# Second router on unscaled rows in idle score columns, values in the mixture's drain, query rotated first, weights split sooner

## What was changed

The repeated values of the cross attention are multiplied before its rows are transposed, and each batch's rows are transposed and multiplied by the query weights by themselves. The rotated blocks start with a query, and the weights of the next group are split one step earlier on ScalarE and GpSimd. The update and the norm of the second batch move into the first score steps. The second router's logits are taken from rows without their root-mean-square factor, which VectorE applies when it adds the bias; its logits and ranks lie in columns of the score banks that the step does not use, and its steps are moved. The first group's rows are transposed within the attention's loop, the second router's parts lie between the first groups, and ScalarE issues the stores of the experts' results.

```diff
--- before.py
+++ after.py
-            if r == 0:
-                return "k", 0
             if r < 3:
-                return "q", r - 1
+                return (("q", 0), ("k", 0), ("q", 1))[r]
...
-        ROPE_AT = {8 * g + s: 3 * g + 3 + k for g in range(NG - 1) for k, s in enumerate((1, 3, 5))}
+        ROPE_AT = {8 * g + s + (g == 0): 3 * g + 3 + k for g in range(NG - 1) for k, s in enumerate((1, 3, 5))}
...
+            sp.wait_ge(d_s, NQ)
+            for b in range(NB):
+                blocks_in(b)
...
+                if kind == "q" and n % 2 and n // 2 + 1 < NG:
+                    low_group(n // 2 + 1)
...
-            pe.wait_ge(s_xu, 2 * NT)
-            transpose_tokens(s_xn, 2, XN, bank)
-            for b in range(NB):
-                pe.wait_ge(s_xt, 2 * NB + b + 1)
-                pe.matmul(bank[5 + b][:, :], WT[:, 1, :], XT[:, b * 512:(b + 1) * 512], start=True, stop=True)\
-                    .then_inc(c_q, 1)
...
-            for q in range(3):
-                if q == 2:
-                    pe.wait_ge(c_vb, NB + 1)
+            pe.wait_ge(s_cc, 64)
+            for q in range(6):
+                if q >= 2:
+                    pe.wait_ge(c_vb, NB + q - 1)
                 values_repeated(q, bank[q % 2])
+
+            pe.wait_ge(c_vb, NB + 6)
+            for b in range(NB):
+                transpose_tokens(s_xn, 2, XN, bank, [b])
+                pe.wait_ge(s_xt, 2 * NB + b + 1)
+                pe.matmul(bank[5 + b][:, :], WT[:, 1, :], XT[:, b * 512:(b + 1) * 512], start=True, stop=True)\
+                    .then_inc(c_q, 1)
...
-                if u < 3:
-                    pe.wait_ge(c_vb, NB + 3 + u)
-                    values_repeated(3 + u, bank[1])
...
+                if q == SQ_AT + 9:
+                    pe.wait_ge(e_r, CONST1 + 1)
+                if q == SQ_AT + 13:
+                    pe.wait_ge(e_r, CONST1 + CHOSEN1 + 14)
...
+            def tokens_transposed(b, dst):
+                pe.wait_ge(d_x1, b + 1)
+                for i in range(TPB):
+                    mm = pe.transpose(dst[:, i * P:(i + 1) * P], X1[:, b * TPB + i, :], ident[:])
+                mm.then_inc(s_xtp, 1)
...
-            project(NB - 1)
             pe.wait_ge(d_vl, 1)
             for u in range(TPB):
                 values(u)
+            project(NB - 1)
             rope_products(2, 0)
-            pe.wait_ge(s_xu, 3 * NT)
             ropes = 3
             for q in range(NQ + 2 * TPB):
+                if q == SQ_AT + 7:
...
+                    pe.wait_ge(d_m, q - 1)
+                    logits(0)
+                if q == SQ_AT + 11:
+                    pe.wait_ge(d_m, q - 1)
+                    ranks(0)
                 if q < NQ:
                     scores_d(q)
-                if q == 3:
+                if q == SQ_AT + 5:
+                    pe.wait_ge(d_t, 2 * (3 * NG - 5) + 1)
+                    tokens_transposed(0, bank[1])
...
-                if q == SQ_AT + 6:
-                    pe.wait_ge(d_t, 2 * (3 * NG - 5) + 1)
-                    transpose_tokens(s_xr, 1, XR, (bank[1], None), [0])
-                if q == SQ_AT + 9:
-                    pe.wait_ge(d_t, 2 * (3 * NG - 3) + 1)
-                    logits(0)
-                if q == SQ_AT + 14:
+                if q == NQ + T_LAG:
                     pe.wait_ge(d_t, 2 * (3 * NG - 1) + 1)
-                    ranks(0)
+                    blocks_transposed1(0)
...
+            where = where_loaded(0)
+            tokens_transposed(1, bank[0])
+            for q in range(4):
+                pe.wait_ge(e_w[q], LOADS0 + 16 * LOADS[q])
+            up1(0, [0])
+            logits(1)
+            up1(0, [1])
+            blocks_transposed1(1)
+            up1(1)
+            blocks_transposed1(2)
+            hidden_transposed(0)
+            ranks(1)
+            up1(2)
+            blocks_transposed1(3)
+            down1(0)
+            hidden_transposed(1)
...
+                if q in ROPE_AT and ends_group(ROPE_AT[q]):
+                    high_group(rope_block(ROPE_AT[q])[1] // 2 + 1)
...
+                act.wait_ge(e_yo, G + 1)
+                act.dma_start(pairs_of(ys1_dram[G // NG1], GROUP1 * (G % NG1), GROUP1), YO[G % 4]).then_inc(e_ys[G % 4], 16)
...
+            for q in range(6):
+                values_own(q, bank[q % 2])
...
-                    dve.tensor_tensor(GZ[:, us, :], LOGITS1[b][:, b * TPB * E1:(b + 1) * TPB * E1]
-                                      .rearrange("p (u e) -> p u e", e=E1), spread(gate_b[:], 1, TPB), ALU.add)\
-                       .then_inc(e_r, 1)
+                    for i, u in enumerate(us_):
+                        ins = dve.scalar_tensor_tensor(GZ[:, u, :], LOGITS1[b][:, i * E1:(i + 1) * E1], rms[:, u:u + 1],
+                                                       gate_b[:], ALU.mult, ALU.add)
+                    ins.then_inc(e_r, 1)
...
+                if q == 0:
+                    update(NB - 1)
                 if q == 1:
-                    norm_twice(1)
-                if q == 6:
+                    row_means(3, 1)
+                if q == 3:
+                    normalise(3, 1)
+                if q == 5:
+                    norm_again(1)
...
-                for part, step in (("top", 10), ("choice", 11), ("offsets", 15), ("slots", 16), ("owners", 18),
+                for part, step in (("top", 7), ("choice", 9), ("offsets", 11), ("slots", 13), ("owners", 16),
...
-            router1["top"]()
-            router1["choice"]()
...
+                    router1["top"]()
+                    router1["choice"]()
+                    hidden1(2)
+                    hidden_out1(0)
+                    hidden1(3)
                     router1["offsets"]()
-                for g in range(NG1):
+                    router1["slots"]()
+                for g in range(0 if b else 1, NG1):
```

More of the change, by code:

```diff
@@ L297, in flamingo_two_layers @@
         T1, T2 = HC[:, 0:2, :], HC[:, 2:4, :]
-        VS = CE[:].rearrange("p j (i d) -> p (j i) d", d=KD)
+        VS = (CE[:].rearrange("p j (i d) -> p (j i) d", d=KD)[:, 0:TPB, :],
+              VBD[:].rearrange("p b c k -> p (b c k)")[:, 1536:2560].rearrange("p (i d) -> p i d", d=KD))
         sc_flat = SC[:].rearrange("p s k -> p (s k)")
@@ L327, in flamingo_two_layers @@
         V_BANK = (bank[2], bank[3], bank[7], bank[7])
-        ROOTS_AT = 1
+        ROOTS_AT = 2
         SQ_AT = 41
@@ L343, in flamingo_two_layers @@
         vbd = VBD[:].rearrange("p b c k -> p (b c k)")
-        XST = vbd[:, 0:3 * 512].rearrange("p (r k) -> p r k", r=3)
+        XST = [vbd[:, r * 512:(r + 1) * 512] for r in (2, 0, 1)]
         HT = vbd[:, 3 * 512:5 * 512].rearrange("p (r k) -> p r k", r=2)
@@ L525, in flamingo_two_layers @@
         LOADS1, LOADS = 16, (5, 1, 1, 1)
-        LOGITS1 = (bank[1], bank[5])
+        LOGITS1 = (bank[2][:, 0:TPB * E1], bank[5][:, 0:TPB * E1])
+        RANK1 = (LOGITS1[0], bank[5][:, P:P + TPB * E1])
+        COUNT1 = (bank[2][:, 256:256 + E1], bank[5][:, 256:256 + E1])
         CONST1, STEPS1 = 3, 27
@@ L542, in wait_rope_sum, with pairs_of @@
                 eng.wait_ge(d_ts, r + 1 - NDVE)
+        def pairs_of(rows, j0, n):
+            return rows.rearrange("(p j) c -> p j c", j=PAIRS1)[:, j0:j0 + n, :]
         def rows_in(ap):
@@ L642, in _ @@
                     experts_in(19, 27, 1)
+                if r == 17:
+                    sp.wait_ge(d_y, NQ // NB)
+                    experts_in(27, E1, 3)
             sp.wait_ge(d_hi, 3 * NG)
@@ L646, in _ @@
             experts_in(10, 19, 2)
[L647 to L651, removed]
             def blocks_in(b):
@@ L655, in blocks_in @@
                 for q in range(4):
[L656 to L667, removed]
+                    sp.dma_start(XS1[b][q], pairs_of(xs1_dram[b], 8 * q, 8)).then_inc(e_xs[b][q], 16)
+            sp.wait_ge(d_s, NQ)
+            for b in range(NB):
+                blocks_in(b)
             for u in range(0, NT, 2):
@@ L738, in _ @@
             pool.wait_ge(c_ob, 1)
+            pool.wait_ge(s_xn, 3 * NT)
             for u in range(NT):
-                pool.wait_ge(s_xn, 2 * NT + u + 1)
                 pool.tensor_tensor(X[:, u, :], X[:, u, :], ob[:], ALU.add).then_inc(c_xb, 1)
@@ L809, in _ @@
                         pool.wait_ge(d_s, 8 * (n - 1))
+                    if r:
+                        pool.wait_ge(d_lo, r)
                     for q in range(2):
@@ L815, in _ @@
                     pool.wait_ge(d_lo, r + 1)
-                if kind == "q" and n % 2 and n // 2 + 1 < NG:
-                    low_group(n // 2 + 1)
                 if r == ROOTS_AT:
@@ L821, in _ @@
                     square_roots(0)
-                if r in (2, 5):
-                    b = r // 3
+                if r in (2, 8):
+                    b = r // 6
                     pool.wait_ge(s_xn, NT * 3 + TPB * (b + 1))
@@ L1158, in logits @@
                 pe.wait_ge(s_xt, 4 * NB + b + 1)
-                for u in range(b * TPB, (b + 1) * TPB):
```

(153 more changed lines are left out.)

22 lines of the change are left out of this document (5 added, 17 removed).

## The computation

```python
x = x + tanh(g_xattn[0]) * L0_xattn(layernorm(x), ctx)        # one head
x = x + tanh(g_ffn[0])   * L0_moe(layernorm(x))               # 8 experts, top 1
x = x + tanh(g_xattn[1]) * L1_xattn(layernorm(x), ctx)        # 16 heads of 8, 77 context rows
x = x + tanh(g_ffn[1])   * L1_ffn(layernorm(x))
# L1_ffn(x):  16 query heads, 4 key heads of 64, window of 128, 32 experts, top 4
h = rmsnorm(x, attn_norm_w);  q, k, v = split(h @ qkv_w + qkv_b)
q, k = rope(q), rope(k)
x = x + softmax_with_sink(q k^T / 8, window) v @ proj_w + proj_b
h2 = rmsnorm(x, ffn_norm_w)
topv, topi = top_k(h2 @ gate_w + gate_b, 4);  gw = softmax(topv)
return x + sum_k gw_k * (silu(h2 @ Wg[topi_k]) * (h2 @ Wu[topi_k])) @ Wd[topi_k]
```

## The kernel as it stood

| what | value |
|---|---|
| median of 3 runs | 482.64 us (482.63 to 491.12) |
| profiled execution | 486.69 us, span 484.9 us |
| granted TensorE clock, mean | 0.866 |
| TensorE matmul busy | 351.2 us (72%) |
| VectorE busy | 295.9 us (61%) |
| ScalarE busy | 212.2 us (44%) |
| GpSimd busy | 209.9 us (43%) |
| chain that ended last | PE 41%, DVE 18%, issue 15%, POOL 14%, DMA 8% |

### One profiled run, no edit

The page is one execution under the profiler, slowest core; times in us unless marked ns, Lnnn a source line. Parts: engine busy times, 40 slices in busy tenths (PEclk is TensorE's granted clock), DMA queues, the critical chain, the costliest instruction groups (busy, mean ns, idle before and its releaser), DMA issues.

```text
span 484.9 us, 8263 instructions
## 1 busy us (share of the span) xinstructions
PE 351.2 (72%) x2683; PEld 306.0 (63%) x2683; DVE 295.9 (61%) x966; ACT 212.2 (44%) x593; POOL 209.9 (43%) x216
## 2 busy tenths in 40 slices
PE   2850598178989737898988989798885896799200
PEld 2840598047988626798988988787784564466100
DVE  4552121359858599779887898789933662135522
ACT  2220265043444214767776777657553443244200
POOL 4025777460000354636455363634472075174372
PEclk9965699669989876799998999899995999799755
DMA  4871365550050021323537232111535032633321
GB/s 114 329 235 34 95 190 188 189 212 2 0 148 1 0 60 45 77 59 78 153 78 222 64 75 73 45 44 42 178 109 205 23 114 77 231 94 99 102 60 32
DMA packets 30434, 50.62 MB, mean 104 GB/s; under 512 B 6756, under 2 KB 19423, under 8 KB 30313
## 3 DMA queue, kind: packets, MB, share of 16 engines
q1 hardware_dynamic: 25972, 40.29, 27.6%
q0 software_dynamic: 3888, 9.59, 6.6%
q10 hardware_dynamic: 533, 0.22, 0.2%
HBM read 33.81 MB, written 13.55 MB: 98 GB/s over the span
## 4 chain that ended last, share of the span: by engine, by line
PE 41%; DVE 18%; issue 15%; POOL 14%; DMA 8%; ACT 2%; POOLq 1%; SPq 0%; DVEq 0%
PE top L1150 5%; PE mid L1283 5%; POOL xs_dram L835 5%; PE bank L1036 3%; PE mid L1123 2%; DVE BIG L1802 2%; PE mid L1124 2%; PE top L1303 2%; DVE BIG L1798 2%; PE bank L1137 2%; PE bank L1259 2%; PE mid L960 1%; POOL W2L L844 1%; PE top L1191 1%; PE bank L890 1%
## 5 line engine op out<-in xcount | busy, mean ns | idle before, releaser
L1150 PE MATMUL top<-BIG,PTC 128*128 128x64 f32 x448 | 60.6, 277 | 9.4 <-ACT PTC L1474 7.5
L1150 PEld LDWEIGHTS top<-BIG,PTC 128*128 128x128 f32 x448 | 57.3, 198 | 12.7 <-ACT PTC L1474 12.1
L835 POOL DMA_INDIRECT xs_dram<-XR,slot x32 | 32.8, 1026 | 36.1 <-DVE slot L1912 20.0
L800 POOL TENSOR_TENSOR BIG<-BIG 128x512 f32<-128x512 f32 x21 | 26.8, 1274 | 42.3 <-DVE BIG L1802 37.0
L1490 ACT ACTIVATE YT<-YT,nm 128x128 f32<-128x128 f32 (+1 forms) x64 | 28.6, 449 | 20.3 <-DVE nm L1950 20.2
L1283 PE MATMUL mid<-BIG,VBD 128*64 (+1 forms) x256 | 34.5, 414 | 3.9 <-ACT VBD L1518 3.2
L1490 ACT ACTIVATE XNS<-XNS,nm 128x256 f32<-128x256 f32 x64 | 32.1, 506 | 11.2 <-DVE nm L1950 11.2
L693 POOL TENSOR_SCALAR ve<-mv 128x4 f32<-128x4 f32 x8 | 1.8, 230 | 78.7 <-DVE mv L1562 78.6
L1124 PE MATMUL mid<-HL,HH 128*128 128x256 f32 (+1 forms) x128 | 35.4, 297 | 0.0
L812 POOL TENSOR_TENSOR HL<-BIG,W2L 64x512 fp32r<-64x512 f32 x16 | 22.9, 1431 | 24.7 <-ACT W2L L1442 24.2
L1945 DVE CUSTOM_DVE_ANT_0 XNS<-mid,own_head 128x256 f32<-128x256 f32 x64 | 24.5, 419 | 10.2 <-PE mid L1124 10.1
(11 more groups left out here) (343 smaller groups left out, 1029.2 us busy)
## 6 DMA issues: line engine op xcount, KB each, us to landing
ys_dram<-W SPq DMA_DIRECT2D x16, 256.0 KB, 2.6
BIG<-in_L_ffn_packed_dram SPq DMA_DIRECT2D x5, 578.0 KB, 9.1
VTH<-HH SPq DMA_DIRECT2D x16, 128.0 KB, 2.3
VTH<-W2H SPq DMA_DIRECT2D x16, 128.0 KB, 2.4
VTL<-HH SPq DMA_DIRECT2D x16, 128.0 KB, 2.3
VTL<-W2H SPq DMA_DIRECT2D x16, 128.0 KB, 2.3
BIG<-in_L_ffn_packed_dram SPq DMA_DIRECT2D x5, 384.0 KB, 4.2
BIG<-in_L_ffn_packed_dram SPq DMA_DIRECT2D x1, 1728.0 KB, 7.5
```

The costliest lines, as they stand in the source:

```text
L800: pool.tensor_tensor(TS[:, r % 2], T1[:, r % 2], T2[:, r % 2], ALU.add).then_inc(d_ts, 1)
L835: pool.indirect_dma_start(xs1_dram[b], bass.IndirectOffsetOnAxis(ap=slot1[:, u, k:k + 1], axis=0), XR[:, u, :], None, bounds_check=SLOTS1 ...
L1150: mm = pe.matmul(o, PT[:, q % 2, (2 * hd + kb) * P:(2 * hd + kb + 1) * P], VS[:, b * TPB + i - 1 + kb, g * DH:(g + 1) * DH], start=(kb == ...
```

## Expected

The kernel was taken as one long chain through three changed stages. Terms 3.1 + 1.5 + 1.5 + 1 + 4.5 - 0.5 sum to 11.1 us saved, giving 471.5 us, range 465 to 479 us.

## Timing with the edit

The kernel now needs 1.7% more time.

The changed kernel takes 494.1 us (median of 4 runs) beside 485.71 us of the kernel before: ratio 1.0174, 95% interval 1.0111 to 1.0237. Measured once more, it took 493.48 us beside 485.35 us: 1.0152, 1.0110 to 1.0195. It is slower, by less than 2%, and both intervals lie above 1; the forecast was 471.5 us.

What follows compares the result with a forecast made beforehand.

Steps and rivals of the forecast that it cites:

- the second router follows the first scatter's landing: Between the two scatters: the second router follows the first scatter's landing, so the earlier shift should carry through to the end.
- The repeated values leave the cross attention's path: Cross attention: repeated values move into TensorE's idle wait before the normalised rows, taking VectorE and TensorE work off the path, 3.1 us.
- The query made per batch starts the scores sooner: Start of the first scores: rotating each batch's query by itself should start them some 1.5 us sooner, by estimate.
- The query rotated first, and the norm moved into the first score steps: First query stack, 8.2 us of TensorE waiting: copies run beside the key's split, update and statistics load VectorE; 1 us net.
- The weights split sooner: Second layer's attention: of the 2.3 us wait for the weights' low half, 1.5 us counted as saved.
- The first router sooner: First scatter's 6.13 us wait for slots: router's first half comes three score steps sooner; GpSimd's rotation limits the gain to 4.5 us.
- The second half's reordering, and stores issued by ScalarE: Towards the end, after the first scatter: reordering the second half and ScalarE issuing stores take back about 0.5 us.
- the way to the other side: Block transposes ahead of the last projection hold it until the scatter lands: second router 12 us later, 484 us; no separate chance.

## Looking back

### Why the prediction was wrong

The forecast was 11.1 us faster, 471.5 us; the kernel is 1.5 to 1.7% slower than before. The main cause is the place of one short piece of work in TensorE's order. The transposes of the first expert group's scattered rows were put ahead of the attention's last two projections. TensorE reached them early, waited 5.0 us for the scatter to land, and made the projections after it, at half clock. The second router needs those projections' rows: its logits began 10.3 us after the first scatter's landing instead of 1.2, and its slots were ready 27.3 us after it instead of 16.0. With these transposes alone put back behind the projections, the kernel measured 0.9995 of the kernel before instead of 1.0152, which is 0.0157 of 485.35 us: 7.6 us, and with the intervals of the two figures 5 to 10 us.

The step of the forecast that failed is that the second router follows the first scatter's landing, so that whatever comes sooner ahead of it comes sooner at the end. It also needs the last projection, and that came no sooner: it began at 361.67 us before, at 370.52 in the changed kernel, at 361.99 with the transposes put back, and at 362.33 with the split and the values' copy undone as well. Ahead of the landing, too, the sum failed: its terms promised 11.6 us up to there, and the first scatter's rows came 3.8 us sooner.

The Trainium skill ("PSUM — Partial Sum Buffer", section "Engine vs sequencer instructions") states that matrix products complete in program order and that the queues of ScalarE, VectorE and GpSimd are strictly first in, first out. The traces agree: the projections stood behind a 5.0 us wait that they did not need, and ScalarE's copies behind one of 3.27 us.

Point by point:

- *The repeated values leave the cross attention's path: 3.1 us. The query made per batch starts the scores sooner: 1.5 us, an estimate.* The first is right in mechanism and size, the second did not show. Counted from the landing of the mixture's rows (93.11 us, before 93.95), the fourth row tile's products began after 37.9 us instead of 41.2, 3.3 us sooner. The first tile's began after 22.2 us instead of 23.2, and the repeated values that lay ahead of it (0.61 us of VectorE and 0.71 us of TensorE) cover that alone. The seventh tile's products began 5.7 us sooner, and what is beyond 3.3 us is luck: 0.8 us the earlier landing, 1.5 us a clock that stayed at 1.00 from 136 to 144 us where it had fallen to 0.60 before.
- *The query rotated first, and the norm moved into the first score steps: 1 us net.* The gain at the first scores was put too low, and a loss behind them was not priced at all, which makes the sign wrong. The first of the second attention's 64 score steps came 3.0 us sooner on top of those 5.7 (2.5 to 3.7 us in the other traces), but 5.6 us went at steps 9 to 11, which took 11.7 us instead of 6.1. TensorE makes the second batch's values there in two neighbouring steps, and the second pair needs VectorE's copy of the first, which came behind the same step's scores. With that copy one step sooner, the interval from step 10 to 11 fell from 6.06 to 2.52 us (1.81 before), and the kernel measured 1.0019.
- *The weights split sooner: 1.5 us saved.* The opposite. The 2.3 us were gone, but ScalarE, which casts the high half, now reached the cast before the load had come and waited 3.27 us with the probabilities' copy behind it. Steps 30 to 33 took 10.9 us instead of 7.2 (8.0 to 12.4 in the other traces with this order); with the split put back 6.4, and the kernel at 1.0045. I had priced the wait that ends and not asked when its input arrives.
- *The first router sooner: 4.5 us.* Near in size: at step 33 the loop was 1.3 us behind the kernel before, and the slots were ready 4.0 us ahead of it, so 5.3 us came between. But they were to come on top of the terms before, and those were gone by then. The loop paid for it as well: at step 55 it was 5.1 us behind. Ahead of step 54 TensorE waited 3.0 us until VectorE had read the router's ranks out of a score bank, a wait that the kernel before does not have and for which the forecast put nothing.
- *The second half's reordering, and stores issued by ScalarE: 0.5 us lost.* Not settled. From the start of the second router's logits to its slots it took 16.9 us in the changed kernel instead of 14.8, but 14.3 with the first group's transposes put back, so the 2.1 us do not come from the reordering alone. What the stores cost was not tried; the second scatter's rows took 1.7 us longer to return behind them.
- *The second router follows the first landing, so the shift carries through to the end.* This is the step that failed most. The landing came 3.8 us sooner, the second scatter's 8.1 us later. The 11.9 us are 11.2 us from landing to slots, 1.0 us less for the scatter's own transfers, and 1.7 us more until its rows were back. The prediction named this very hold-up as the way to the other side, with 12 us, but gave "slower" 0.04 and kept the full gain for everything else.

With all three waits undone the kernel measured 0.9928 of the kernel before, 3.5 us faster, so what remains of the change is worth a third of the forecast. Its lead at score step 0 in that trace (5.9 us) is down to 1.6 us at step 11, and the last step, 63, begins 0.7 us later than before. Two of TensorE's waits lie on that way, 1.1 us for the low weights between steps 9 and 10 and 2.9 us for the router's ranks ahead of step 54; neither was undone by itself, and what else takes the lead there stays open. The second scatter's rows are back 3.4 us sooner than before (409.95 against 413.31 us), and the span ends 1.7 us sooner.

### What to carry to other kernels

When work is moved to an earlier place in an engine's queue, ask when its inputs arrive and what stands behind it: a piece that waits there holds everything after it, needed or not. Put what waits for a transfer behind the work that some other chain needs. A forecast that sums gains per stage must follow each lead to the next place where engines meet; three holds cost 5.6, 3.7 and 11.9 us in the trace here, and undone together they gave back 10.9 us where singly they gave 19. A lead read from one execution can hold some of the clock's luck, 1.5 us here; other traces of the same order tell it apart.

### What the runs showed of the hardware

A landing time is not a constant of a transfer. The group's 192 KB of weights took 2.6 us in the median of eight loads (below), but the chain of the kernel after has one of 7.11 us (second row), issued right behind a load of two experts' weights and one of eight (third row, 384 KB, and fourth, 1536 KB). It was slow wherever it stood behind these two: 6.7 to 8.4 us in all eight traces, 7.8 us before. That the large loads cause it was not tried by itself:

```profile
W<-in_qkv_w_groups_dram SPq DMA_DIRECT2D x8, 192.0 KB, 2.6
```

```profile
256.72 7.11 DMA W<-in_qkv_w_groups_dram
```

```profile
BIG<-in_L_ffn_packed_dram SPq DMA_DIRECT2D x5, 384.0 KB, 3.5
...
BIG<-in_L_ffn_packed_dram SPq DMA_DIRECT2D x1, 1536.0 KB, 7.2
```

And the loads of the second scatter's rows ended later in all runs of the changed order: the first of them is 5.66 us on the chain where it was 3.99 before (4.91 to 5.78 us in the others). ScalarE's queue then carries the stores and GpSimd the gathers, but whether these cause it was not tried.
